# One fused edge-addition-and-maximum instruction per attention head in a four-layer graph network

## The chip, the cores and the metric

The kernel runs on the 8 cores of one Trainium2 chip. Every core works on its own 8 of the 64 graphs, and nothing is exchanged between cores. The metric is the device time in microseconds (us) of the slowest core. Profiles are of one execution, on its slowest core; engines are called PE (TensorE's matmuls), PEld (its weight loads), DVE (VectorE), ACT (ScalarE), POOL (GpSimd) and SP (SyncE).

## The reference, cut to what matters

Each graph has 128 nodes with 256 features and a 128x128 adjacency matrix. Four layers follow one another: layers 0 and 2 are attention with 8 heads, layers 1 and 3 are attention with one head behind a mask. The change touches the two layers with heads:

```python
# layer 0
logits = jnp.einsum('bhqd,bhkd->bhqk', q, k) / np.sqrt(DK)
logits = logits + jnp.log(jnp.clip(adj, ADJ_MIN, None))[:, None, :, :]
attn = jax.nn.softmax(logits, axis=-1)
...
# layer 2
scores = jnp.einsum('bihd,bjhd->bhij', Q, K) / jnp.sqrt(jnp.float32(hd))
soul_bias = a[:, :, None] + c[:, None, :] + b_g
scores = scores + (soul_bias + jnp.log(adjacency + EPS))[:, None, :, :]
attn = jax.nn.softmax(scores, axis=-1)
```

So the same 128x128 edge term is added to the scores of all 8 heads of a graph, and the softmax needs one maximum per node and head.

## The kernel before, in words

The work is cut into items. An item is a pair of graphs (`j` = 0, 1) in one layer with heads; there are 8 of them, `t` = 0 to 7: items 0 to 3 are layer 0, items 4 to 7 are layer 2. The masked layer behind an item follows two items later (`m = t - 2`), and its last part three items later (`m - 1`). The graphs of the head layers are counted by `g = 2 * t + j`, from 0 to 15. The order of every engine's work is written out by hand, engine by engine, and the engines meet at semaphores. In this document stage `t` is what DVE does from the edge addition of graph (`t`, 0) to that of (`t` + 1, 0).

One graph goes through an item like this. PE writes the scores of the 8 heads into `SC` (`pe_scores`, L393), a PSUM tile of 128x8x128 that all graphs share: the scores of the next graph may be written when the semaphore `sum_done` says that these were read. DVE adds the edge term and writes `att` in SBUF (`dve_add_edges`, L936), and takes the 8 maxima of `att`, negated, into `negmax` (`dve_head_max`, L945), which sets `max_done`. ACT takes the exponentials head by head (`act_exps`, L702), with `negmax` as bias and the row sums as a second output, four heads at a time (`hf` = 0, 1). DVE takes the reciprocals of the sums (`dve_reciprocals`, L953), POOL scales `att` by them (`pool_scale`, L1169), PE transposes the scaled heads (`pe_transpose_att`, L409), ACT copies them to SBUF (`act_att`, L710), and PE multiplies them with the values (`pe_attend`, L427).

What lies around the change in a stage, in the order of DVE's queue: edge addition (t, 0); low part of the attention output of the item before, graph 0 (`dve_low_out`, L966, items of layer 0 alone); end of masked item m - 1 (`dve_masked_out`, L1059); low part of the features of masked item m (`dve_masked_low_x`, L1009); head maximum (t, 0); low part of the features of item t + 1 (`dve_low_x`, L901); edge addition (t, 1); reciprocals (t, 0), first half; `dve_low_out` of graph 1; head maximum (t, 1); reciprocals (t, 0), second half; the residual of item t - 1 (`dve_residual`, L974) or, from item 4 on, `dve_add_out` (L1003); the keys of item t + 1 (`dve_keys`, L910); and the rest of the stage. In layer 2 a stage begins with `dve_edge_bias` (L922), which builds the edge term of both graphs, 128x128 each.

PE's queue in the same stage: scores (t, 0); masked products and transposes of m - 1 and m; scores (t, 1); `pe_transpose_x` (L314), which writes `bank_a` after DVE read its last contents in `dve_masked_low_x`; attention (t - 1, 1); `pe_masked_values`; queries of t + 1; `pe_project_out` (needs both `dve_low_out`); keys of t + 1; `pe_masked_spread` (also into `SC`); transposes (t, 0); values of t + 1. ACT casts `xT_hi` (L673) for item t + 1 right before the exponentials (t, 0).

Of the kernel before, what the change touches and what calls it, by code (L numbers as in the profile page):

```python
# [17 lines left out]
ALU = mybir.AluOpType  # L18
ACT = mybir.ActivationFunctionType
AX = mybir.AxisListType  # L20

CORES = 8
G, N, D, H = 64 // CORES, 128, 256, 8
DK = D // H
P = 128
# [6 lines left out]
ITEMS = 2 * PAIRS  # L32
MASKED_AFTER = 2
LAST_POOL_HEADS = H - 2
HALF = H // 2
BOTH = (0, 1)
LAST = ITEMS - 1
# [26 lines left out]
def wait(eng, sem, value):  # L64

    if value > 0:
        eng.wait_ge(sem, value)
# [7 lines left out]
def layer_of(item):  # L75
    return item // PAIRS


def pair_of(item):
    return item % PAIRS  # L80


def exists(item):
    return 0 <= item < ITEMS
# [12 lines left out]
def build(nc, x, adj, weights, fc_rev, smalls, row_consts, out):  # L97
    ctx = ExitStack()
    with ctx:  # L99
        def sb(name, shape, dt=FP32):  # L100
            return ctx.enter_context(nc.sbuf_tensor(name, shape, dt))

        def sem(name):
            return ctx.enter_context(nc.semaphore(name))
# [34 lines left out]
        att = sb("att", [P, 2, H, N])  # L139
        attT = sb("attT", [P, 2, H, N])  # L140
        negmax = sb("negmax", [P, 2, H])
# [30 lines left out]
        SC = ctx.enter_context(nc.psum_tensor("SC", [P, H, N], FP32))  # L172
# [27 lines left out]
        q_ready, q_done, k_ready, k_done = sem("q_ready"), sem("q_done"), sem("k_ready"), sem("k_done")  # L200
        v_ready, v_done = sem("v_ready"), sem("v_done")
        kb_ready, edge_done = sem("kb_ready"), sem("edge_done")
        s_ready, sum_done, max_done = sem("s_ready"), sem("sum_done"), sem("max_done")
        exp_half, rec_half, scale_half = sem("exp_half"), sem("rec_half"), sem("scale_half")
        at_ready, at_done, pv_ready = sem("at_ready"), sem("at_done"), sem("pv_ready")
        last_scale = sem("last_scale")
# [486 lines left out]
        def act_exps(act, n, j, hf):  # L693

            g = 2 * n + j
            if hf == 0:
                act.wait_ge(max_done, g + 1)
                wait(act, rec_half, 2 * (g - 1))
            elif g == 2 * ITEMS - 1:
                act.wait_ge(max_done, g + 2)  # L700
            for s in range(hf * HALF, (hf + 1) * HALF):
                ins = nc.scalar.activation(att[:, j, s, :], att[:, j, s, :], ACT.Exp, bias=negmax[:, j, s:s + 1],  # L702
                                           accum_out=asum[:, j, s:s + 1])
            ins.then_inc(exp_half, 1)

# [153 lines left out]
        def dve_split_w(dve, s):  # L859
            dve.wait_ge(load_w[s], 16)  # L860
            nc.vector.tensor_copy(w_hi[:, s, :, 0:D], w_raw[:, s]).then_inc(w_hi_done[s], 1)
            dve.wait_ge(w_hi_done[s], 1)
            dve_low_w(dve, s)
# [62 lines left out]
        def dve_add_edges(dve, n, j):  # L926
            g = 2 * n + j
            dve.wait_ge(s_ready, g + 1)
            wait(dve, at_ready, g - 1)
            if layer_of(n) == 0:  # L930
                dve.wait_ge(log_done, 1)
                edges = log_adj[:, 0, 2 * n + j, :]
            else:
                dve.wait_ge(edge_done, 2 * pair_of(n) + j + 1)
                edges = edge_b[:, j, :]
            nc.vector.tensor_tensor(att[:, j, :, :], SC[:, :, :], edges.unsqueeze(1).broadcast_to([P, H, N]),  # L936
                                    ALU.add).then_inc(sum_done, 1)

        def dve_head_max(dve, n, j):
            g = 2 * n + j  # L940
            dve.wait_ge(sum_done, g + 1)
            wait(dve, exp_half, 2 * (g - 1))
            parts = [slice(0, HALF), slice(HALF, H)] if g == 2 * ITEMS - 1 else [slice(0, H)]
            for heads in parts:
                nc.vector.tensor_reduce(negmax[:, j, heads], att[:, j, heads, :], AX.X, ALU.max, negate=True)\  # L945
                    .then_inc(max_done, 1)

        def dve_reciprocals(dve, n, j, hf):
            g = 2 * n + j
# [112 lines left out]
        @block.vector  # L1062
        def _(dve):
            nc.vector.memset(warm[:, :], 0.0).then_inc(warm_set, 1)
            dve_split_w(dve, 0)
            for t in range(-1, LAST):
                m = t - MASKED_AFTER
                if exists(t) and layer_of(t) == 1:
                    dve_edge_bias(dve, t)
                if exists(t):  # L1070
                    dve_add_edges(dve, t, 0)
                if exists(t - 1) and layer_of(t - 1) == 0:
                    dve_low_out(dve, t - 1, 0)
                if t == 0:
                    dve_low_x(dve, t + 1)
                if exists(m - 1):
                    dve_masked_reciprocal(dve, m - 1, BOTH)
                    dve_masked_out(dve, m - 1, BOTH)
                    dve_masked_low_x(dve, m, BOTH)
                if exists(t):  # L1080
                    dve_head_max(dve, t, 0)
                if t == 1:
                    dve_low_x(dve, t + 1)
                if m == 0:
                    dve_masked_low_x(dve, m, BOTH)
                if t not in (0, 1):
                    dve_low_x(dve, t + 1)
                if t == 0:
                    dve_gates(dve, 0)
                if exists(t):  # L1090
                    dve_add_edges(dve, t, 1)
                    dve_reciprocals(dve, t, 0, 0)
                if exists(t - 1) and layer_of(t - 1) == 0:
                    dve_low_out(dve, t - 1, 1)
                if t == 1:
                    dve_gates(dve, 1)
                    dve_gates_2(dve)
                if t == -1:
                    dve_low_w(dve, 1)
                    dve_low_w(dve, 2)  # L1100
                if exists(t):
                    dve_head_max(dve, t, 1)
                    dve_reciprocals(dve, t, 0, 1)
                if exists(t - 1):
                    if layer_of(t - 1) == 0:
                        dve_residual(dve, t - 1)
                    else:
                        dve_add_out(dve, t - 1, BOTH)
                dve_keys(dve, t + 1)
                if t == 0:  # L1110
                    dve_row0(dve)
                if exists(t):
                    dve_reciprocals(dve, t, 1, 0)
                if exists(m):
                    dve_masked_logits(dve, m, BOTH)
                if exists(t):
                    dve_reciprocals(dve, t, 1, 1)
                if exists(t - 1) and layer_of(t - 1) == 0:
                    dve_center(dve, t - 1)
                if t == 0:  # L1120
                    dve_low_w(dve, 3)
                    dve.wait_ge(log_done, 2)
                    nc.vector.tensor_scalar(log_adj[:, 1], log_adj[:, 1], row_all[:, R_G:R_ALL], None, ALU.add)\
                        .then_inc(log_const, 1)
                if exists(t - 1) and layer_of(t - 1) == 0:
                    dve_norm(dve, t - 1)
            dve_edge_bias(dve, LAST)
            dve_add_edges(dve, LAST, 0)
            dve_head_max(dve, LAST, 0)
            dve_masked_reciprocal(dve, LAST - 3, BOTH)  # L1130
            dve_masked_out(dve, LAST - 3, BOTH)
            dve_masked_low_x(dve, LAST - 2, BOTH)
            dve_add_edges(dve, LAST, 1)
            dve_reciprocals(dve, LAST, 0, 0)
            dve_head_max(dve, LAST, 1)
            dve_reciprocals(dve, LAST, 0, 1)
            dve_masked_values(dve, LAST - 2)
            dve_add_out(dve, LAST - 1, BOTH)
            dve_reciprocals(dve, LAST, 1, 0)
            dve_reciprocals(dve, LAST, 1, 1)  # L1140
            dve_last_scale(dve)
            dve_masked_high_x(dve, LAST - 1)
            dve_masked_low_x(dve, LAST - 1, BOTH)
            dve_masked_logits(dve, LAST - 2, BOTH)
            dve_add_out(dve, LAST, (0,))
            dve_add_out(dve, LAST, (1,))
            dve_masked_logits(dve, LAST - 1, (0,))
            dve_masked_low_x(dve, LAST, (0,))
            dve_masked_low_x(dve, LAST, (1,))
            dve_masked_logits(dve, LAST - 1, (1,))  # L1150
            dve_masked_reciprocal(dve, LAST - 2, BOTH)
            dve_masked_logits(dve, LAST, (0,))
            dve_masked_logits(dve, LAST, (1,))
            dve_masked_reciprocal(dve, LAST - 1, BOTH)
            dve_masked_out(dve, LAST - 2, BOTH)
            dve_masked_out(dve, LAST - 1, BOTH)
            for j in BOTH:
                dve_masked_reciprocal(dve, LAST, (j,))
            for j in BOTH:
                dve_masked_out(dve, LAST, (j,))  # L1160
# [134 lines left out]
```

## Time and profile before

| | |
|---|---|
| median of 3 runs | 163.22 us (162.3 to 163.75) |
| the profiled execution | 163.57 us, of which the span of its slowest core is 161.8 us |
| spans of the cores | 157.0 us (core 1, mean granted clock 0.986) to 161.8 us (core 7, 0.935) |
| PE, PEld busy | 136.6 and 112.6 us |
| DVE busy | 121.7 us |
| ACT busy | 111.3 us |
| POOL busy | 69.7 us |

The span goes from the first to the last instruction of the slowest core; the execution's time is 1.8 us more. Busy times of an engine are sums of its instructions. All rows below are of core 7. Where two instructions of one engine follow each other without a wait, the second starts a little before the first one's recorded end, so the distance from start to start is what one costs in a queue; "pitch" stands for that distance.

### The profile page before, as it was taken

The page shows a single profiled execution, that of the slowest core. Times are in us where ns is not written, and L with a number is a line of the kernel's source. Part 1 is how long each engine was busy: PE and PEld are TensorE (multiplying, and loading weights), DVE is VectorE, ACT ScalarE, POOL GpSimd, SP SyncE. Part 2 cuts the span into 40 slices and gives each one's busy share as a digit, 9 for nine tenths or more (in the row PEclk, how much of TensorE's full clock was granted, in tenths as well). Part 3 has the DMA queues.
Part 4 walks back from the last instruction along what each step waited for, and adds up shares of the span by engine and source line. Part 5 has one row for each costly group of instructions (what it writes and reads, how often), then busy time and mean ns, then how long its engine had stood idle before and what let it go on. Part 6 is the DMA issues. An engine that isn't in the chain of part 4 may idle for free. (4 is left out here: it accounts for less than half of the span.)

```text
span 161.8 us, 3428 instructions; the slowest of 8 cores (157.0 to 161.8 us)
## 1 busy us (share of the span) xinstructions
PE 136.6 (84%) x1132; PEld 112.6 (70%) x1132; DVE 121.7 (75%) x238; ACT 111.3 (69%) x400; POOL 69.7 (43%) x77
## 2 busy tenths in 40 slices
PE   6398899899838999779967999589988997957982
PEld 1196699589635997569945798369966996836760
DVE  0183564998596849997997879988866976969874
ACT  3139629999925768639881698619985997995770
POOL 1045022993694226615460254632553335468300
PEclk9969659999995699999996999999999999999999
DMA  4999920000000000000000000000000000100005
GB/s 74 279 256 297 297 118 0 0 2 6 0 0 0 4 0 0 0 4 2 0 2 0 4 2 0 0 4 2 0 4 0 0 4 0 67 2 4 0 0 194
DMA packets 2705, 6.59 MB, mean 41 GB/s; under 512 B 256, under 2 KB 1408, under 8 KB 2560
## 3 DMA queue, kind: packets, MB, share of 16 engines
q1 hardware_dynamic: 2544, 6.29, 13.2%
q8 instruction: 9, 0.15, 0.4%
q10 hardware_dynamic: 144, 0.08, 0.2%
q14 instruction: 8, 0.07, 0.1%
HBM read 5.32 MB, written 1.05 MB: 39 GB/s over the span
## 5 line engine op out<-in xcount | busy, mean ns | idle before, releaser
L1169 POOL TENSOR_TENSOR att<-att,rsum 128x512 f32<-128x512 f32 (+1 forms) x32 | 34.1, 1067 | 50.9 <-DVE rsum L953 50.9
L702 ACT ACTIVATE att<-att,negmax 128x128 f32<-128x128 f32 x128 | 49.8, 396 | 3.0 <-DVE negmax L945 3.0
L702 ACT ACTIVATION_READ_ACCUMULATOR att<-att,negmax 128x1 f32 x128 | 24.9, 194 | 0.0
L710 ACT COPY attT<-AT 128x1024 f32<-128x1024 f32 x16 | 16.2, 1012 | 8.8 <-PE AT L409 8.7
L393 PE MATMUL SC<-KBD,QT 64*128 64x256 f32 x128 | 20.5, 442 | 1.3 <-DVE att L936 1.3
L945 DVE TENSOR_REDUCE negmax<-att 128x8 f32<-128x1024 f32 (+1 forms) x17 | 19.5, 1150 | 0.0
L409 PE MATMUL AT<-small,att 128*128 128x128 f32 x128 | 16.8, 274 | 2.8 <-POOL att L1169 2.8
L409 PEld LDWEIGHTS AT<-small,att 128*128 128x128 f32 x128 | 14.2, 141 | 4.1 <-POOL att L1169 4.0
L1191 POOL TENSOR_TENSOR X<-X,row_all 128x512 f32<-128x512 f32 (+1 forms) x9 | 10.3, 1149 | 14.7 <-PE bank_a L314 12.4
L393 PEld LDWEIGHTS SC<-KBD,QT 64*128 64x128 f32 x128 | 12.6, 209 | 5.2 <-issue 4.2
L314 PE MATMUL bank_a<-small,X 128*128 128x128 f32 x56 | 9.8, 302 | 6.8 <-DMA small<-in_smalls 2.7
L314 PEld LDWEIGHTS bank_a<-small,X 128*128 128x128 f32 x56 | 6.9, 152 | 11.4 <-DMA small<-in_smalls 3.6
L936 DVE TENSOR_TENSOR att<-SC,log_adj 128x1024 f32<-128x1024 f32 x8 | 9.7, 1215 | 3.2 <-PE SC L393 3.2
L953 DVE RECIPROCAL rsum<-asum 128x4 f32<-128x4 f32 x32 | 5.6, 174 | 8.0 <-ACT att L702 7.7
L1184 POOL TENSOR_TENSOR X<-X,row_all 128x512 f32<-128x512 f32 x8 | 11.3, 1416 | 0.0
L910 DVE SCALAR_TENSOR_TENSOR KBD<-bank_a,small,head_mask 128x512 f32<-128x512 f32 x14 | 9.7, 737 | 1.4 <-PE bank_a L297 1.4
L427 PE MATMUL bank_d<-attT,V 128*32 128x128 f32 x240 | 10.1, 288 | 0.2 <-issue 0.2
L673 ACT CAST xT_hi<-bank_a 128x512 fp32r<-128x512 f32 x8 | 4.7, 586 | 8.0 <-PE bank_a L314 8.0
L560 PE MATMUL bank_cb<-VX,probT 128*128 128x256 f32 x24 | 7.1, 425 | 3.3 <-DVE edge_b L922 3.3
L936 DVE TENSOR_TENSOR att<-SC,edge_b 128x1024 f32<-128x1024 f32 x8 | 9.7, 1214 | 0.0
L728 ACT CAST mxT_hi<-bank_a 128x512 fp32r<-128x512 f32 x6 | 3.5, 587 | 8.8 <-PE bank_a L314 8.8
L279 PE MATMUL bank_cb<-w_hi,xT_hi 128*128 128x256 f32 (+1 forms) x32 | 9.5, 297 | 0.0
(182 smaller groups left out, 355.9 us busy)
## 6 DMA issues: line engine op xcount, KB each, us to landing
w_raw<-in_weights SPq DMA_DIRECT2D x1, 1280.0 KB, 17.1
w_raw<-in_weights SPq DMA_DIRECT2D x4, 256.0 KB, 6.7
row_all<-in_rows SPq DMA_DIRECT2D x1, 770.5 KB, 13.6
X<-in_x SPq DMA_DIRECT2D x1, 768.0 KB, 10.1
out<-X SPq DMA_DIRECT2D x3, 256.0 KB, 2.2
ADJ<-in_adj SPq DMA_DIRECT2D x1, 512.0 KB, 7.6
fc_raw<-in_fc_rev SPq DMA_DIRECT2D x1, 512.0 KB, 11.5
X<-in_x SPq DMA_DIRECT2D x1, 256.0 KB, 5.7
```

Of the source, the lines that this page charges most:

```text
L314: mm = nc.tensor.transpose(o[:, k * PN + j * N:k * PN + (j + 1) * N], X[:, 2 * pair + j, k * P:(k + 1) * P], ident)
L393: mm = nc.tensor.matmul(SC[:, at:at + HPR, :], QT[feats, m, part], KBD[feats, m, :, part], start=True, stop=True)
L409: mm = nc.tensor.transpose(AT[:, s, :], att[:, j, s, :], ident)
L427: mm = nc.tensor.matmul(attend_bank(n, j)[r * DK:(r + 1) * DK, j * D + m * N:j * D + (m + 1) * N], V[:, n % 2, j, h * DK:(h + 1) * DK], at ...
L702: ins = nc.scalar.activation(att[:, j, s, :], att[:, j, s, :], ACT.Exp, bias=negmax[:, j, s:s + 1], accum_out=asum[:, j, s:s + 1])
L710: nc.scalar.copy(attT[:, j, :, :], AT[:, :, :]).then_inc(at_done, 1)
L910: ins = nc.vector.scalar_tensor_tensor(KBD[:, m, :, :], key_bank(n)[:, m * PN:(m + 1) * PN].unsqueeze(1).broadcast_to([P, HPR, PN]), bcol[ ...
L936: nc.vector.tensor_tensor(att[:, j, :, :], SC[:, :, :], edges.unsqueeze(1).broadcast_to([P, H, N]), ALU.add).then_inc(sum_done, 1)
L945: nc.vector.tensor_reduce(negmax[:, j, heads], att[:, j, heads, :], AX.X, ALU.max, negate=True)\
L1169: nc.gpsimd.tensor_tensor(att[:, j, part, :], att[:, j, part, :], rsum[:, j, part].unsqueeze(2).broadcast_to([P, part.stop - part.start, N ...
L1184: nc.gpsimd.tensor_tensor(xp, xp, row.unsqueeze(1).broadcast_to([P, 2, D]), ALU.add).then_inc(xb_done, 1)
L1191: nc.gpsimd.tensor_tensor(xp, xp, row.unsqueeze(1).broadcast_to([P, len(js), D]), ALU.add)\
```

## The change

The two DVE instructions per graph, a 128x1024 addition and a 128x1024 maximum, are replaced by eight instructions of 128x128, one per head. Each of them adds the edge term to the scores of its head, multiplies by -1, writes the result to `att`, and writes the minimum of the result, which is the negated maximum, to one column of `negmax`. They stand where the addition stood. `max_done` is gone: the exponentials wait for `sum_done`, which now comes with the eighth instruction, and take `att` with a scale of -1. For the last graph, the maximum had been taken in two halves, and is no longer. The wait for the exponentials of the graph before last moves from the maximum to the front of the eight.

```diff
@@ act_exps
             if hf == 0:
-                act.wait_ge(max_done, g + 1)
+                act.wait_ge(sum_done, g + 1)
                 wait(act, rec_half, 2 * (g - 1))
-            elif g == 2 * ITEMS - 1:
-                act.wait_ge(max_done, g + 2)
             for s in range(hf * HALF, (hf + 1) * HALF):
-                ins = nc.scalar.activation(att[:, j, s, :], att[:, j, s, :], ACT.Exp, bias=negmax[:, j, s:s + 1],
+                ins = nc.scalar.activation(att[:, j, s, :], att[:, j, s, :], ACT.Exp, bias=negmax[:, j, s:s + 1], scale=-1.0,
                                            accum_out=asum[:, j, s:s + 1])
@@ dve_add_edges, dve_head_max
-            nc.vector.tensor_tensor(att[:, j, :, :], SC[:, :, :], edges.unsqueeze(1).broadcast_to([P, H, N]),
-                                    ALU.add).then_inc(sum_done, 1)
-
-        def dve_head_max(dve, n, j):
-            g = 2 * n + j
-            dve.wait_ge(sum_done, g + 1)
             wait(dve, exp_half, 2 * (g - 1))
-            parts = [slice(0, HALF), slice(HALF, H)] if g == 2 * ITEMS - 1 else [slice(0, H)]
-            for heads in parts:
-                nc.vector.tensor_reduce(negmax[:, j, heads], att[:, j, heads, :], AX.X, ALU.max, negate=True)\
-                    .then_inc(max_done, 1)
+            for s in range(H):
+                ins = nc.vector.tensor_tensor_reduce(att[:, j, s, :], SC[:, s, :], edges, -1.0, 3.0e38, ALU.add, ALU.min,
+                                                     negmax[:, j, s:s + 1])
+            ins.then_inc(sum_done, 1)
```

In the order of DVE's queue the four lines that call `dve_head_max` are dropped (two in the loop over the stages, two for the last item); nothing else moves.

## Rows read from the trace of the kernel before

**Rows 1.** The page's first part: busy us of each engine, share of the span, instructions.

```profile
PE 136.6 (84%) x1132; PEld 112.6 (70%) x1132; DVE 121.7 (75%) x238; ACT 111.3 (69%) x400; POOL 69.7 (43%) x77
```

**Rows 2.** Stretches 2 and 3: us; busy per engine (instructions); granted clock; DMA share; GB/s.

```profile
47.91:67.36 19.45, 18.04 (x140) 14.92 (x140) 14.90 (x28) 13.13 (x48) 8.98 (x9) 0.82 0.00 1
67.36:84.98 17.62, 14.80 (x139) 12.60 (x138) 15.96 (x32) 12.89 (x50) 7.88 (x8) 1.00 0.01 2
```

**Rows 3.** Waits of the whole span: engine, line, releaser: total us, times, longest.

```profile
ACT att L702 <- DVE negmax L945: 3.0, 4, 1.4
...
PE SC L393 <- DVE att L936: 1.3, 3, 0.6
```

**Rows 4.** DVE in order of time, stage 3: start, us, instruction, [idle before, releaser].

```profile
67.36 1.21 DVE L936 TENSOR_TENSOR att<-SC,log_adj 128x1024 f32<-128x1024 f32 x1
68.50 0.41 DVE L966 TENSOR_TENSOR oT_lo<-bank_d,oT_hi 128x256 fp32r<-128x256 f32 x1
68.83 0.15 DVE L1051 RECIPROCAL prec<-psum 128x2 f32<-128x2 f32 x1
...
69.86 0.68 DVE L1009 TENSOR_TENSOR mxT_lo<-bank_a,mxT_hi 128x512 fp32r<-128x512 f32 x1
70.45 1.21 DVE L945 TENSOR_REDUCE negmax<-att 128x8 f32<-128x1024 f32 x1
...
72.58 1.22 DVE L936 TENSOR_TENSOR att<-SC,log_adj 128x1024 f32<-128x1024 f32 x1
73.71 0.17 DVE L953 RECIPROCAL rsum<-asum 128x4 f32<-128x4 f32 x1
73.80 0.40 DVE L966 TENSOR_TENSOR oT_lo<-bank_d,oT_hi 128x256 fp32r<-128x256 f32 x1
...
76.41 0.69 DVE L974 TENSOR_TENSOR yres<-bank_cb,X 128x512 f32<-128x512 f32 x1 [0.91 <-PE bank_cb L281]
```

**Rows 5.** PE in order of time, stage 3.

```profile
68.72 1.13 PE L393 MATMUL SC<-KBD,QT 64*128 64x256 f32 x8 [0.57 <-DVE att L936]
70.69 0.63 PE L314 MATMUL bank_a<-small,X 128*128 128x128 f32 x4 [0.83 <-DVE mxT_lo L1009]
...
74.78 0.28 PE L279 MATMUL bank_cb<-w_hi,oT_hi 128*128 128x256 f32 x1
```

**Rows 6.** DVE in order of time: the edge terms of item 4 and the addition behind them.

```profile
84.98 0.60 DVE L922 SCALAR_TENSOR_TENSOR edge_b<-bank_cb,node_b,log_adj 128x128 f32<-128x128 f32 x2
85.50 1.21 DVE L936 TENSOR_TENSOR att<-SC,edge_b 128x1024 f32<-128x1024 f32 x1
```

**Rows 7.** ACT in order of time, stage 3: the first of the exponentials.

```profile
71.83 0.41 ACT L702 ACTIVATE att<-att,negmax 128x128 f32<-128x128 f32 x1
72.14 0.19 ACT L702 ACTIVATION_READ_ACCUMULATOR att<-att,negmax 128x1 f32 x1
72.23 0.39 ACT L702 ACTIVATE att<-att,negmax 128x128 f32<-128x128 f32 x1
```

**Rows 8.** DVE in order of time, stage 4.

```profile
87.75 0.88 DVE L1059 SCALAR_TENSOR_TENSOR X<-bank_cb,prec,X 128x256 f32<-128x256 f32 x2 [0.65 <-PE bank_cb L560]
89.34 0.69 DVE L1009 TENSOR_TENSOR mxT_lo<-bank_a,mxT_hi 128x512 fp32r<-128x512 f32 x1 [0.71 <-ACT mxT_hi L728]
```

**Rows 9.** Stage 5 in order of time, DVE, then POOL, then PE.

```profile
106.46 0.88 DVE L1059 SCALAR_TENSOR_TENSOR X<-bank_cb,prec,X 128x256 f32<-128x256 f32 x2 [0.20 <-PE bank_cb L560]
107.63 0.69 DVE L1009 TENSOR_TENSOR mxT_lo<-bank_a,mxT_hi 128x512 fp32r<-128x512 f32 x1 [0.29 <-ACT mxT_hi L728]
...
111.73 1.04 POOL L1169 TENSOR_TENSOR att<-att,rsum 128x512 f32<-128x512 f32 x1 [3.46 <-DVE rsum L953]
...
114.66 1.04 PE L409 MATMUL AT<-small,att 128*128 128x128 f32 x8
```

**Rows 10.** The last item in order of time: DVE's first addition; ACT's exponentials of graph 1.

```profile
135.50 1.22 DVE L936 TENSOR_TENSOR att<-SC,edge_b 128x1024 f32<-128x1024 f32 x1
...
142.09 0.39 ACT L702 ACTIVATE att<-att,negmax 128x128 f32<-128x128 f32 x1
```

More of the change, by code:

```diff
@@ L202, in build @@
         kb_ready, edge_done = sem("kb_ready"), sem("edge_done")
-        s_ready, sum_done, max_done = sem("s_ready"), sem("sum_done"), sem("max_done")
+        s_ready, sum_done = sem("s_ready"), sem("sum_done")
         exp_half, rec_half, scale_half = sem("exp_half"), sem("rec_half"), sem("scale_half")
@@ L1079, in _ @@
                     dve_masked_low_x(dve, m, BOTH)
-                if exists(t):
-                    dve_head_max(dve, t, 0)
                 if t == 1:
@@ L1101, in _ @@
                 if exists(t):
-                    dve_head_max(dve, t, 1)
                     dve_reciprocals(dve, t, 0, 1)
@@ L1128, in _ @@
             dve_add_edges(dve, LAST, 0)
-            dve_head_max(dve, LAST, 0)
             dve_masked_reciprocal(dve, LAST - 3, BOTH)
@@ L1134, in _ @@
             dve_reciprocals(dve, LAST, 0, 0)
-            dve_head_max(dve, LAST, 1)
             dve_reciprocals(dve, LAST, 0, 1)
```

## The prediction

> **What bounds the kernel now.** I read the spans of the cores, then the page's busy times, then the busy times cut into stretches by stage, then the waits, and last the order of time of each engine. No engine is full: PE is busy 84% of the span, DVE 75%, ACT 69% [rows 1]. The stretches say more. Stage 3 lasts 17.62 us, and DVE works 15.96 of them [rows 2]: there the stage is little more than DVE's queue. Stage 2 is longer, 19.45 us, with DVE at 14.90 and the granted clock at 0.82 [rows 2]: part of its matmuls ran at the lower of PE's two levels. The waits show how the queues mesh. PE waits three times for the edge addition to free the scores' tile, 1.3 us in all, and ACT four times for the maxima, 3.0 us in all [rows 3]. In stage 3 one sees the loop: the addition starts at 67.36, PE's scores of the other graph wait 0.57 us for it and start at 68.72, PE's next transposes wait 0.83 us for DVE's low part and start at 70.69, DVE's second addition starts at 72.58, the low part behind it at 73.80, the projection at 74.78, and DVE waits 0.91 us for that before it goes on at 76.41 [rows 4, 5]. DVE and PE wait for each other in turn, and what makes DVE later at one of these hand-overs makes the stage longer.
>
> **What the change removes and adds.** Removed per graph: an addition with a pitch of 1.14 us (67.36 to 68.50) and a maximum of about the same (1.21 us busy, as the addition) [rows 4], together 2.28 us. Added: eight instructions of 128x128, which no row shows. The nearest row is that of the edge terms: 128x128, one stream from PSUM and one from SBUF, two arithmetic steps. Two of them take 0.52 us from the first one's start to the next instruction (84.98 to 85.50), 0.26 us each [rows 6]. From below: additions cost 0.33 us for 256 columns (68.50 to 68.83) and 1.14 for 1024 [rows 4], so 1.05 ns a column and 0.06 fixed, 0.195 us for 128 columns.
>
> Then there is the second output, the minimum. On ACT, an instruction with such an output has a second one behind it that reads it out; it adds 0.09 us of pitch (72.14 to 72.23) [rows 7]. DVE's small instructions cost the same when they wait for nothing: 0.09 us (73.71 to 73.80) [rows 4]. I take 0.26 + 0.09 = 0.35 us per head, by these nearest rows, or 2.8 us per graph. The ends: 0.195 us with no read-out, 1.56 us per graph; and 0.34 (the second of the pair in [rows 6], 0.60 less 0.26) plus 0.17 (a small instruction's full length [rows 4]) with no overlap, 0.51 us or 4.1 us per graph.
>
> The Trainium skill ("VectorE: DVE Perf Modes", section "The TRN2 errata") has a fixed latency paid by every instruction, 120 cycles plus one per column at 0.96 GHz for PSUM sources: 0.258 us for 128 columns, which [rows 6] bear out. By its table eight instructions (2.07 us) would cost less than the pair (2.32 us), and the sum would be that of rival 1. The same page ("Two Vector instructions with no wait between them") counts an operation that also writes its accumulator as two instructions; [rows 7] show that for ACT, no row of before shows it for DVE, and by it the sum is the one below.
>
> With 2.8 us DVE's own work grows by 0.5 us per graph. But more counts where the time falls. The tile of scores, and DVE's queue behind the addition, are free 2.8 - 1.14 = 1.66 us later; the maximum's 1.14 us are won back only later in the queue. Against that, the maxima come earlier. That helps nobody from stage 3 to 6: the exponentials of graph 0 stand behind the cast of the next features, and start without idle time (71.83) [rows 7].
>
> **The walk.** Each stage is counted from its first addition.
>
> - Stage 0: DVE waits for the exponentials between its second addition and the next keys; that covers the growth. Zero.
> - Stages 1 and 2: PE's scores of graph 1 wait for the addition now (two of the three waits of [rows 3]), so they go 1.6 us later, and what follows in PE's queue with them, the projection too; DVE waits for the projection. +1.6 each, 3.2.
> - Stage 3: behind the fused work of graph 0 stand the low part, the masked output and the masked low part, which started at 69.86 with DVE hardly waiting: +1.55 (1.66 less a gap of 0.1). PE's transposes wait for it (70.69 [rows 5]), so the second fused block starts 1.55 late, at 74.13, and ends 2.8 later, at 76.93. A reciprocal (0.09) and the low part (0.4) follow, and the projection can begin at about 77.5 instead of 74.78, where it had 0.6 us of slack (73.80 + 0.40 to 74.78). +1.55 + 1.66 - 0.6 = +2.6.
> - Stage 4: DVE waited 0.65 and 0.71 us in front of the masked output and the low part [rows 8]; they swallow 1.36 and another gap of 0.1, so the second block starts 0.2 late. Then as in stage 3: 0.2 + 1.66 - 0.6 = +1.3.
> - Stages 5 and 6: waits of 0.20 and 0.29 us [rows 9] and gaps of 0.1 are swallowed, second block +1.05. There is no projection here, but the reciprocals of graph 0 stand behind the block: POOL's first scaling moves from 111.73 by 1.05 + 1.66 to 114.45, its second follows at 115.5 and ends at 116.55, and PE's transposes, at 114.66 until now [rows 9], start at 116.65. +2.0 each, 4.0.
> - The last item: fused work from 135.50 to 138.3, masked output and low part to 139.9, second block to 142.7; ACT starts the exponentials of graph 1 at 142.85 instead of 142.09 [rows 10], as the maxima no longer come in halves. +0.75.
>
> Sum: 3.2 + 2.6 + 1.3 + 4.0 + 0.75 = 11.85 us. The profiled execution took 163.57 us (span 161.8), and so would become 175.4; it was 0.35 above the median, so against the median: 163.22 + 11.85 = 175.1, say **175 us**.
>
> Edits that I cost at nothing: the scale of -1 on ACT keeps instruction, columns and count; if each became 0.01 us longer, 128 would make 1.3 us, part of it hidden where ACT idles. The wait for the exponentials now stands ahead of the sums, with all of DVE's queue behind it, but the addition waited already for the transposes of that same graph, which come after them. No DMA or queue of SP is touched; POOL's scalings keep their length.
>
> The same walk at other prices: 1.56 us per graph gives +1.1 us, 2.1 gives +4.5, 3.6 gives +22.8, 4.1 gives +29.8. The steps grow because past some 2 us every stage pays for both blocks.
>
> **The rivals.**
>
> *Rival 1, no read-out, 0.26 us per head, 2.1 us per graph.* DVE's total falls a little. For it: nothing in DVE's rows shows a second instruction. Against it: ACT's do [rows 7]. The walk still loses, 0.9 in each of stages 1 and 2, 1.2 in stage 3, 0.45 in stage 4 and 0.55 in each of 5 and 6: 4.5 us, 168 us. Chance 0.17.
>
> *Rival 2, the read-out waits for the whole of its instruction, or the fused instruction costs more than its nearest row.* 0.45 us per head and more, 186 us at 3.6 us per graph, 193 at 4.1. For it: an instruction that no row shows, and no second row that bounds its start. Against: ACT's read-out does not wait longer [rows 7]. Chance 0.27.
>
> *Rival 3, the other side: the earlier maxima pay.* Place: ACT's four waits for the maxima, in stages 0 to 2, 3.0 us in all [rows 3]. If the block ends well before the maximum did, these shrink, and at most 3.0 us are won; the price is the later release of the scores, +1.1 us at 1.56 us per graph. 163.2 - 3.0 + 1.1 = 161.3 us. It decides only below about 1.6 us per graph, 0.2 us per head, which is the lower end. Chance 0.06, partly within 1%.
>
> My forecast, 2.3 to 3.3 us per graph, has the remaining 0.50.
>
> **How the numbers follow.** The range goes from rival 1 (168) to a little past 3.6 us per graph (187); some 0.1 is left out below it (rival 3 and the cheaper part of rival 1), and 0.1 above. Beyond the price, PE's clock is open: PE waits longer at the scores, and stage 2 shows what lower clock costs (19.45 against 17.62 us [rows 2]); such a stage more or fewer, 1.8 us, lies within the range. Within 1%, about what a measurement of this kernel can tell from no change, is only the lower end of the price, 0.04; faster by over 1%, 0.04; slower, 0.92.
>
> **What would show it.** The pitch of the eight, and whether each has a second instruction, decide among forecast and rivals: 2.8 us from the first start to the next instruction of the queue. PE's scores of graph 1 should wait some 2 us for DVE in stages 1 to 3; stage 3's projection should start some 10 us behind its first fused instruction (7.4 before); in stages 5 and 6 PE's transposes should wait for POOL. ACT should wait for DVE no more than now. The forecast is wrong if the price is off, each 0.1 us per head being worth about 10 us, or if the stages grow by less than both blocks' delay, because a wait that I did not see swallows it.

## The result and the profile after

| | before | after |
|---|---|---|
| median | 163.37 us (162.3 to 163.75, 4 runs) | 165.51 us (165.17 to 166.58, 4 runs) |
| the profiled execution | 163.57 us, span 161.8 | 165.17 us, span 163.4 |
| spans of the cores | 157.0 to 161.8 us | 160.3 to 163.4 us |

The ratio, taken over all eight runs, is 1.0152, with a 95% interval of 1.0084 to 1.0220: slower by some 2.5 us (the medians alone differ by 2.1). The forecast was 175 us with a range from 168 to 187. The sign was right, the size was not.

Stage by stage, from the first addition (or first fused instruction) of each item to that of the next, taking for each stage the shortest of the 8 cores, so that a core with its clock at the lower level in that stage doesn't count (in stage 2 no core kept the upper level throughout, neither before nor after):

```
stage          0     1     2     3     4     5     6   last
before       12.4  16.8  17.8  18.1  18.3  15.0  15.5  26.3
after        12.3  17.3  18.9  18.9  18.9  15.1  15.5  26.2
predicted      0  +1.6  +1.6  +2.6  +1.3  +2.0  +2.0  +0.75
```

The loss lies in stages 1 to 4, +0.5, +1.0, +0.7 and +0.6; stages 5, 6 and the last item, from which 4.75 us were expected, give next to nothing (+0.1 in stage 5). Stage 2 is the least sure: the cores of before lie between 17.8 and 20.2 us there, those of after between 18.9 and 20.1, and the medians differ by 0.9. Cores whose granted clock had the same mean in this stage, 0.91, took 18.41 and 18.45 us before (cores 1 and 0) and 18.85 and 18.87 after (cores 5 and 2), which makes +0.4. (From addition to addition stage 3 of before lasts 18.1 us; the 17.62 of the prediction stop at the edge terms of item 4.)

The busy times answer to [rows 1]; the slowest core is core 2 now. DVE has less to do, 112.2 us against 121.7, in 461 instructions against 238.

```profile
PE 134.5 (82%) x1132; PEld 110.8 (68%) x1132; DVE 112.2 (69%) x461; ACT 111.0 (68%) x400; POOL 69.6 (43%) x77
```

Why, the page's groups of instructions show (count, then busy us in all and mean ns of one, then idle time before them). Each fused instruction has a second one behind it, which reads out the minimum:

```profile
L936 DVE CUSTOM_DVE_ANT_0 att<-SC,log_adj 128x128 f32<-128x128 f32 x64 | 14.1, 283 | 4.0 <-ACT log_adj L763 3.0
L936 DVE DVE_READ_ACCUMULATOR2_ANT negmax<- 128x1 f32 x128 | 10.5, 82 | 0.0
L700 ACT ACTIVATE att<-att,negmax 128x128 f32<-128x128 f32 x128 | 49.8, 397 | 0.3 <-DVE negmax L936 0.3
```

DVE in order of time, stage 3, core 2, answers to [rows 4]:

```profile
68.69 0.28 DVE L936 CUSTOM_DVE_ANT_0 att<-SC,log_adj 128x128 f32<-128x128 f32 x1
68.91 0.08 DVE L936 DVE_READ_ACCUMULATOR2_ANT negmax<- 128x1 f32 x1
68.91 0.28 DVE L936 CUSTOM_DVE_ANT_0 att<-SC,log_adj 128x128 f32<-128x128 f32 x1
...
70.38 0.41 DVE L958 TENSOR_TENSOR oT_lo<-bank_d,oT_hi 128x256 fp32r<-128x256 f32 x1
...
71.75 0.68 DVE L1001 TENSOR_TENSOR mxT_lo<-bank_a,mxT_hi 128x512 fp32r<-128x512 f32 x1
73.86 0.69 DVE L899 TENSOR_TENSOR xT_lo<-bank_a,xT_hi 128x512 fp32r<-128x512 f32 x1 [1.43 <-ACT xT_hi L673]
74.47 0.28 DVE L936 CUSTOM_DVE_ANT_0 att<-SC,log_adj 128x128 f32<-128x128 f32 x1
...
76.25 0.39 DVE L958 TENSOR_TENSOR oT_lo<-bank_d,oT_hi 128x256 fp32r<-128x256 f32 x1
...
78.44 0.69 DVE L966 TENSOR_TENSOR yres<-bank_cb,X 128x512 f32<-128x512 f32 x1 [1.03 <-PE bank_cb L281]
```

The read-out (68.91) starts in the same moment as the next fused instruction. So the eight go from 68.69 to 70.38: 1.69 us per graph, 0.211 per head. That is less than the 2.28 us of the pair and more than the addition's 1.14 alone, by 0.55. PE of the same stretch answers to [rows 5]:

```profile
70.61 1.14 PE L393 MATMUL SC<-KBD,QT 64*128 64x256 f32 x8 [1.12 <-DVE negmax L936]
72.58 0.63 PE L314 MATMUL bank_a<-small,X 128*128 128x128 f32 x4 [0.84 <-DVE mxT_lo L1001]
...
76.69 0.39 PE L279 MATMUL bank_cb<-w_hi,oT_hi 128*128 128x256 f32 x1
76.92 0.28 PE L280 MATMUL bank_cb<-w_lo,oT_hi 128*128 128x256 f32 x1
```

The scores of graph 1 wait 1.12 us for DVE (0.57 before), the masked low part starts 3.06 us into the stage (2.50 before), the transposes 3.89 us (3.33 before), and from the transposes on PE works to the projection's end with one short halt: the projection's second matmul comes 0.23 us behind its first, where it came 0.12 us behind it before. DVE waits for that at the residual, 9.75 us into the stage (9.05 before). The 0.6 us of work that DVE saves per graph turned into waits. Of the waits in the whole span (total us, times, longest), PE's for the scores went from 1.3 to 3.0, and ACT's for the maxima from 3.0 [rows 3] to 0.3 (the last of the groups above); DVE now waits 11.9 us for the sums and 9.3 for the cast (7.7 and 3.4 before).

```profile
DVE rsum L945 <- ACT att L700: 11.9, 11, 3.2
DVE xT_lo L899 <- ACT xT_hi L673: 9.3, 6, 3.0
PE SC L393 <- DVE negmax L936: 3.0, 3, 1.1
```

In most of the runs of the experiments below several cores ran at a lower granted clock, those of the kernel before too (its medians there are 168 to 169 us), so stages are compared as in the table above, each with the shortest of its cores, and the medians, given beside those of before on the same chip, decide nothing by themselves.

### The profile page after: what moved, and what is told of

It reads as the page before. It is cut to its first block and busy times, and to the rows that moved or that the text cites. A ratio compares the mean times of both kernels' runs of the same rounds, so it can differ in the third digit from the quotient of the medians.

```text
span 163.4 us, 3651 instructions; the slowest of 8 cores (160.3 to 163.4 us)
## 1 busy us (share of the span) xinstructions
PE 134.5 (82%) x1132; PEld 110.8 (68%) x1132; DVE 112.2 (69%) x461; ACT 111.0 (68%) x400; POOL 69.6 (43%) x77
## 5 line engine op out<-in xcount | busy, mean ns | idle before, releaser
L393 PE MATMUL SC<-KBD,QT 64*128 64x256 f32 x128 | 20.0, 434 | 3.3 <-DVE negmax L936 3.0
L936 DVE CUSTOM_DVE_ANT_0 att<-SC,log_adj 128x128 f32<-128x128 f32 x64 | 14.1, 283 | 4.0 <-ACT log_adj L763 3.0
L314 PE MATMUL bank_a<-small,X 128*128 128x128 f32 x56 | 9.2, 290 | 7.7 <-DMA small<-in_smalls 2.9
L936 DVE CUSTOM_DVE_ANT_0 att<-SC,edge_b 128x128 f32<-128x128 f32 x64 | 14.1, 286 | 0.0
L945 DVE RECIPROCAL rsum<-asum 128x4 f32<-128x4 f32 x32 | 5.6, 175 | 12.1 <-ACT att L700 11.9
L899 DVE TENSOR_TENSOR xT_lo<-bank_a,xT_hi 128x512 fp32r<-128x512 f32 x8 | 5.5, 691 | 9.4 <-ACT xT_hi L673 9.3
L936 DVE DVE_READ_ACCUMULATOR2_ANT negmax<- 128x1 f32 x128 | 10.5, 82 | 0.0
L681 ACT ACTIVATE QT<-bank_cb,bq 128x256 f32<-128x256 f32 x14 | 5.8, 470 | 6.5 <-PE bank_cb L297 6.5
## 6 DMA issues: line engine op xcount, KB each, us to landing
w_raw<-in_weights SPq DMA_DIRECT2D x1, 1280.0 KB, 17.8
```

The source lines that it names most:

```text
L314: mm = nc.tensor.transpose(o[:, k * PN + j * N:k * PN + (j + 1) * N], X[:, 2 * pair + j, k * P:(k + 1) * P], ident)
L393: mm = nc.tensor.matmul(SC[:, at:at + HPR, :], QT[feats, m, part], KBD[feats, m, :, part], start=True, stop=True)
L936: ins = nc.vector.tensor_tensor_reduce(att[:, j, s, :], SC[:, s, :], edges, -1.0, 3.0e38, ALU.add, ALU.min, negmax[:, j, s:s + 1])
```

## The experiments

**What one head costs.** e6 takes the fused instruction apart, e7 asks why the nearest row was dearer, e5 sets the price that I had predicted.

In e6 the kernel before adds head by head, and its maximum stays. In e7 the edge terms of the kernel before are built with a constant, which leaves one of their terms out. In e5 the changed kernel has a copy behind every fused instruction.

```diff
@@ e6
-            nc.vector.tensor_tensor(att[:, j, :, :], SC[:, :, :], edges.unsqueeze(1).broadcast_to([P, H, N]),
-                                    ALU.add).then_inc(sum_done, 1)
+            for s in range(H):
+                ins = nc.vector.tensor_tensor(att[:, j, s, :], SC[:, s, :], edges, ALU.add)
+            ins.then_inc(sum_done, 1)
@@ e7
-                nc.vector.scalar_tensor_tensor(edge_b[:, j, :], VB[j][:, 3 * N:4 * N], node_b[:, j, 0:1],
+                nc.vector.scalar_tensor_tensor(edge_b[:, j, :], VB[j][:, 3 * N:4 * N], 0.0,
@@ e5
+                ins = nc.vector.tensor_copy(pad[:, s, 0:80], SC[:, s, 0:80])
```

> The kernel before with the addition as eight of 128x128, the maximum kept as it was. Theory 1 (an instruction of 128 columns costs 0.06 us and 1.05 ns per column, and the fused one's second output costs nothing beyond it): 0.20 us each, 1.6 us per graph; the release comes 0.46 us later, so 2 to 2.5 us are lost as in the changed kernel, 165.5 to 166 us, although DVE does more. Theory 2 (128 columns cost 0.26 us as the edge terms do, the fused instruction is cheaper by its own form): 2.1 us per graph and about 168 us.

> The kernel before with a constant 0 in place of the per-node scalar operand in the edge terms (this leaves out the node's own term of layer 2). Theory 1 (the pointer to a scalar per partition is what makes that row dearer than the fused instruction): the pair's pitch goes from 0.26 to 0.20 us each. Theory 2 (it is the form of the instruction): it stays at 0.26. The time is as before in either case.

> The changed kernel with a copy of 80 columns from the scores to a scratch tile behind each fused instruction, which changes no result; the block is to last 2.8 us per graph, the price of the prediction. Theory 1 (the prediction's walk holds and only its price was wrong): 163.3 + 11.85 = 175 us, or 176.5 if stage 4 loses as stage 3 does, 2.6 us, since the waits that were to swallow the delay there belong to a low clock of the core shown. Theory 2 (the walk also overstates what a delay does, because waits that it does not see swallow it): under 170 us.

e6, DVE on core 3, stage 3: eight additions, and the next instruction of the queue.

```profile
66.78 1.66 DVE L937 TENSOR_TENSOR att<-SC,log_adj 128x128 f32<-128x128 f32 x8
68.37 0.40 DVE L967 TENSOR_TENSOR oT_lo<-bank_d,oT_hi 128x256 fp32r<-128x256 f32 x1
```

1.59 us, 0.199 each. The fused instruction with its read-out, 0.211, is thus 0.012 dearer than a plain addition of the same size. The eight additions cost stages 1, 3 and 4 +0.7, +0.5 and +0.3 us (17.4, 18.6 and 18.6), some three quarters of what the changed kernel loses in these three, though the maximum is still there. So a longer block in this place loses time without any fused instruction. (Median 171.42 us, before 168.1.)

e7, DVE on core 2, the two edge terms of item 4 and the addition behind them, as in [rows 6]:

```profile
82.99 0.47 DVE L922 SCALAR_TENSOR_TENSOR edge_b<-bank_cb,log_adj 128x128 f32<-128x128 f32 x2
83.40 1.23 DVE L936 TENSOR_TENSOR att<-SC,edge_b 128x1024 f32<-128x1024 f32 x1
```

0.41 us for two, 0.205 each, against 0.26 with `node_b` as a scalar per partition. The extra 0.055 us of my nearest row belonged to that scalar, which the fused instruction doesn't have. (Median 166.95 us, before 168.1.)

e5, DVE and then PE on core 7, stage 3; then PE's granted clock in two stretches behind (the seventh figure of a row, ahead of the DMA share):

```profile
68.49 0.28 DVE L937 CUSTOM_DVE_ANT_0 att<-SC,log_adj 128x128 f32<-128x128 f32 x1
68.70 0.23 DVE L939 COPY pad<-SC 128x80 f32<-128x80 f32 x1
68.85 0.28 DVE L937 CUSTOM_DVE_ANT_0 att<-SC,log_adj 128x128 f32<-128x128 f32 x1
...
71.36 0.41 DVE L960 TENSOR_TENSOR oT_lo<-bank_d,oT_hi 128x256 fp32r<-128x256 f32 x1
```

```profile
71.58 1.91 PE L394 MATMUL SC<-KBD,QT 64*128 64x256 f32 x8 [2.31 <-DVE pad L939]
```

```profile
71.50:73.50 2.00, 1.91 (x8) 1.17 (x8) 1.81 (x5) 0.00 (x0) 0.00 (x0) 0.57 0.00 0
73.50:75.50 2.00, 1.95 (x21) 1.38 (x21) 0.21 (x1) 0.82 (x3) 0.00 (x0) 0.57 0.03 8
```

With 0.359 us per head, 2.87 per graph, the median is 183.96 us against 168.1, some 16 more; the stages sum to 18 more (+1.1, +2.1, +3.4, +3.6, +2.9, +2.3, +1.6, +1.0). So the waits don't swallow such a price; the walk, with 11.85 us at 2.8, understated it. One part of that is in the rows: behind a wait of 2.31 us PE's eight matmuls took 1.91 us where the changed kernel's take 1.14, and the granted clock stood at 0.57, mostly the lower of its two levels (1.2 GHz). No core of e5 kept the upper level (2.4 GHz) through stage 2 or stage 3 (means of at most 0.84 and 0.92), where in stage 3 all cores of before stood at 1.00; how much of the 18 us this makes was not separated.

**Which block it is.** In e8 only the first graph of an item is fused, in e9 only the second; the other graph keeps addition and maximum where they stood.

```diff
@@ e8; in e9 with j != 1
+            if j != 0:
+                nc.vector.tensor_tensor(att[:, j, :, :], SC[:, :, :], edges.unsqueeze(1).broadcast_to([P, H, N]),
+                                        ALU.add).then_inc(sum_done, 1)
+                return
```

> The fused instructions for the first graph of every item alone; the second graph keeps the 128x1024 addition and the 128x1024 maximum where they stood. Theory 1 (the first block is the one in the hand-over: the scores' tile and DVE's queue up to the masked low part, which PE's transposes wait for, come free 0.55 us later in each of stages 1 to 4): nearly all of the changed kernel's loss stays, +0.5, +0.8, +0.7, +0.6 us in stages 1 to 4, about 2.2 to 2.6 us above the kernel before. Theory 2 (my prediction's walk: both blocks count, the second one delays the projection): about half of it, +1.2 us.

> The fused instructions for the second graph of every item alone; the first graph keeps the addition and the maximum. Theory 1: the second block hides behind PE's masked values and queries, and DVE's queue before the residual has a wait of 0.9 us that swallows 0.55: within 0.5 us of the kernel before. Theory 2: about +1.2 us.

e9: 16.7, 18.0, 18.3 and 18.4 us in stages 1 to 4, that is 0, +0.2, +0.1 and +0.1; median 167.84 us against 168.12 of before. e8: 17.3 in stage 1, the full +0.5, and 19.0 in stage 2; from stage 3 on every core of its profile had a low clock, and where the granted clock of a stage is the same, 0.81, it takes 19.9 against 19.3 of e9 in stage 3 and 19.9 against 19.7 in stage 4. Its median is 171.95 us, the ratio to before 1.0269 (0.9994 to 1.0544). The loss hangs on the first block, as the first theory said; the second is nearly free. e8's own size stays unsure.

**What the first block holds up.** Two things wait for its end: the scores' tile, and DVE's queue. e1 releases the first four heads early. e2, e3 and e4 put the masked low part ahead in the queue: in the changed kernel, in the kernel before, and together with e1's release.

```diff
@@ e1, dve_add_edges
+                if s == HALF - 1:
+                    ins.then_inc(half_done, 1)
@@ e1, pe_scores
-            wait(pe, sum_done, g)
+            wait(pe, half_done, g)
...
+            for half in range(2):
+                if half:
+                    wait(pe, sum_done, g)
+                for m in range(KT):
@@ e2, e3, e4
                     dve_add_edges(dve, t, 0)
+                if exists(m - 1):
+                    dve_masked_low_x(dve, m, BOTH)
                 if exists(t - 1) and layer_of(t - 1) == 0:
                     dve_low_out(dve, t - 1, 0)
...
                     dve_masked_out(dve, m - 1, BOTH)
-                    dve_masked_low_x(dve, m, BOTH)
```

> The changed kernel, but PE may write the scores of the first four heads of the next graph once the first four fused instructions are done, and the other four after all eight (PE's score matmuls are put in that order). Theory 1 (the loss is a hand-over that comes 0.55 us later, 1.69 against 1.14 us of addition; in stages 1 and 2 PE's scores wait for it): stages 1 and 2 come back to what they were, 2 x 0.55 us; stages 3 and 4 hang on DVE's masked low part, which stands behind the block in DVE's own queue, and keep their loss: 164.4 us where the changed kernel has 165.5. Theory 2 (the release of the scores' tile doesn't matter, the loss is all in DVE's queue): 165.5 us.

> The changed kernel with one move in DVE's queue: the masked low part stands right behind the fused block of graph 0, ahead of the low part of the attention output and the masked output. Theory 1 (in stages 3 and 4 PE's transposes wait for the masked low part, and DVE then idles 1.43 us for the next features): the two steps that are moved back fall into that idle time; the masked low part comes up to 1.37 us earlier in stage 3, of which PE can use 0.9 (its scores end at 71.7), 0.6 in stage 4, 0.25 in stage 5: 1.7 us less, 163.8 us. Theory 2 (DVE's order is not what holds PE): 165.5 us.

> The same move in the kernel before. Theory 1: the maximum stands between the masked low part and the next features there, and fills what would be idle time; the two moved steps then come on top, the low part of the next features starts when it did (72.0 against 71.97 in stage 3), and the time stays at 163.3 us. Rival (the order was bad whatever the instructions): 1 to 2 us less, as in the fused kernel.

> Both edits, the release by halves and the masked low part first, in the changed kernel. Theory 1: 1.1 and 1.7 us add up, and in stage 3 the scores that end earlier add some 0.5: 162 to 162.7 us, below the kernel before. Theory 2: no more than the better of the two alone.

e1: stages 1, 3 and 4 take 17.2, 18.9 and 18.9 us; nothing is won but 0.1 (median 171.88 us, before 168.06). Stage 2 takes 19.4 us on its shortest core, whose clock was lower than that of the changed kernel's shortest (0.83 against 0.91), and shows no gain either. That says little about the tile, since the release undid itself. PE on core 4, scores of graph 1 in stage 1, and scores that waited for nothing:

```profile
31.80 1.88 PE L395 MATMUL SC<-KBD,QT 64*128 64x256 f32 x8
...
42.88 1.14 PE L395 MATMUL SC<-KBD,QT 64*128 64x256 f32 x8
```

The matmuls use 64 rows each (64*128), and where all may start, two start in the same moment, one of each half: 1.14 us. Where one half starts early, its matmuls run alone and the other's follow alone: 1.88 us at a granted clock of 1.00, and the end is where it was but for 0.1 us.

e2, e3 and e4: 19.7, 19.6 and 19.7 us in stage 4, 16.0 in stage 5 and 16.5 in stage 6, 0.8 to 1.3 more per stage than the kernel that each was made from (medians 174.62, 173.53 and 173.8 us, before 168.06). Where a gain was in question all three lose. e2, PE's transposes of stages 3 and 4, core 4, and the masked low part of stage 4:

```profile
67.76 0.66 PE L314 MATMUL bank_a<-small,X 128*128 128x128 f32 x4 [0.75 <-DVE X L1051]
...
87.46 0.66 PE L314 MATMUL bank_a<-small,X 128*128 128x128 f32 x4 [1.64 <-DVE X L1051]
```

```profile
85.34 0.69 DVE L1001 TENSOR_TENSOR mxT_lo<-bank_a,mxT_hi 128x512 fp32r<-128x512 f32 x1 [0.80 <-ACT mxT_hi L726]
```

The transposes of item t + 1 need `X` too: the masked output of m - 1 writes the same pair of graphs. Now they wait for that, and in stage 4 DVE stands 0.80 us in front of the low part with the masked output behind it. Both must come before the transposes; what doesn't have to is the low part of the attention output (0.33 us of pitch) and the masked reciprocal (0.24). e10 moves these two in the changed kernel, e11 in the kernel before.

```diff
@@ e10, e11
+                if exists(m - 1):
+                    dve_masked_reciprocal(dve, m - 1, BOTH)
                 if exists(t):
                     dve_add_edges(dve, t, 0)
-                if exists(t - 1) and layer_of(t - 1) == 0:
+                if t == 1:
                     dve_low_out(dve, t - 1, 0)
...
-                    dve_masked_reciprocal(dve, m - 1, BOTH)
                     dve_masked_out(dve, m - 1, BOTH)
...
+                if t != 1 and exists(t - 1) and layer_of(t - 1) == 0:
+                    dve_low_out(dve, t - 1, 0)
                 if t not in (0, 1):
                     dve_low_x(dve, t + 1)
```

> The changed kernel with two instructions taken out from between the first block and the masked low part: the low part of the attention output of graph 0 (0.33 us of pitch) goes behind the masked low part, into the 1.43 us that DVE waits before the low part of the next features, and the masked reciprocal (0.24 us) goes ahead of the block. Nothing else changes. Theory 1 (what counts is the time from the start of the first block to the masked low part): stages 3 and 4 become 0.5 us shorter each, stage 2 up to 0.3 us, in all 1.0 to 1.4 us less than the changed kernel, about 1 us above the kernel before. Theory 2 (what counts is DVE's work in the stage, which does not change): no difference from the changed kernel.

> The same two moves in the kernel before (the low part goes behind the maximum of graph 0, ahead of the low part of the next features, where DVE waits 0.30 us). Theory 1: PE's transposes start 0.5 us earlier in stages 3 and 4, but the maximum stands in the gap, so DVE wins only its wait of 0.30 us before the low part; the projection, which follows PE's transposes and not the second block, comes up to 0.5 us earlier: 0.6 to 1.0 us less than the kernel before. Theory 2: no difference from the kernel before.

e10: stages 3 and 4 take 18.3 and 18.4 us, 0.6 and 0.5 less than the changed kernel, with the same work on DVE; stages 1 and 2 stay (17.3 and 18.9). In stage 2 I had expected up to 0.3, and nothing came: PE's transposes there follow the scores and do not wait for the masked low part. Median 170.58 us, before 168.12. In stages 3 and 4 that is the first theory's number; the second theory, no difference, falls. PE and then DVE in stage 3, core 4, which begins at 63.00:

```profile
64.90 1.13 PE L393 MATMUL SC<-KBD,QT 64*128 64x256 f32 x8 [1.18 <-DVE negmax L936]
66.29 0.63 PE L314 MATMUL bank_a<-small,X 128*128 128x128 f32 x4 [0.25 <-DVE mxT_lo L1001]
```

```profile
65.46 0.68 DVE L1001 TENSOR_TENSOR mxT_lo<-bank_a,mxT_hi 128x512 fp32r<-128x512 f32 x1
66.06 0.41 DVE L958 TENSOR_TENSOR oT_lo<-bank_d,oT_hi 128x256 fp32r<-128x256 f32 x1
```

The transposes come 3.29 us into the stage, as in the kernel before (3.33).

e11 misses: median 169.09 us against 168.12, ratio 1.0028 (0.9944 to 1.0112). PE in stage 3, core 7:

```profile
67.78 0.64 PE L427 MATMUL bank_d<-attT,V 128*32 128x128 f32 x16 [0.83 <-DVE oT_lo L966]
```

I had put the low part behind the maximum, and PE's attention of graph 1 waits for it: what the transposes won was lost one matmul group later, and more: stages 3 and 4 take 18.5 and 19.2 us, 0.4 and 0.9 above before. e12 puts it ahead of the maximum; e13 is e12 with e9's fused second graph.

```diff
@@ e12, e13
                     dve_masked_low_x(dve, m, BOTH)
+                if exists(t - 1) and layer_of(t - 1) == 0:
+                    dve_low_out(dve, t - 1, 0)
                 if exists(t):
                     dve_head_max(dve, t, 0)
```

> The kernel before with the masked reciprocal ahead of the addition of graph 0 and the low part of the attention output of graph 0 directly behind the masked low part, ahead of the maximum (in the run before it stood behind the maximum, and PE's attention of graph 1 waited 0.83 us for it). Theory 1 (the way from the start of the first block to PE's transposes sets stages 3 and 4): the transposes start some 0.5 us earlier, stages 3 and 4 become 0.4 to 0.6 us shorter each, about 1 us less than the kernel before in all. Theory 2 (DVE's work in the stage sets it): no difference from the kernel before.

> The same order with the fused instructions for the second graph alone. Theory 1: as the run with this order and no fused instruction, within 0.3 us in each of stages 3 and 4, since the second block is not on that way: about 0.5 to 1 us less than the kernel before. Theory 2: 0.6 us of DVE's work less in every stage, so 1 us or more less than the run with this order alone.

e12: stage 3 takes 17.6 us, 0.5 less than before, as the first theory said; stage 4 stays at 18.3, where that theory had 0.4 to 0.6 less. PE's transposes in stage 3, core 4 (begins at 63.33), and DVE in stage 4 (begins at 80.93):

```profile
66.05 0.63 PE L314 MATMUL bank_a<-small,X 128*128 128x128 f32 x4 [0.24 <-DVE mxT_lo L1009]
```

```profile
82.34 0.88 DVE L1059 SCALAR_TENSOR_TENSOR X<-bank_cb,prec,X 128x256 f32<-128x256 f32 x2 [0.21 <-PE bank_cb L560]
83.50 0.69 DVE L1009 TENSOR_TENSOR mxT_lo<-bank_a,mxT_hi 128x512 fp32r<-128x512 f32 x1 [0.29 <-ACT mxT_hi L728]
```

The transposes of stage 3 start 2.72 us into it (3.33 before). In stage 4 the freed time goes into two waits: the masked product on PE and the cast on ACT come no earlier, so the low part starts at 2.57 us where it started at 2.65. e13 takes 17.7 and 18.4 us: the second block is nearly free here too. Medians: 171.41 us (e12) and 167.79 (e13), before 168.89; e13's ratio is 0.9928 (0.9832 to 1.0024). With stage 2 left aside (18.3 and 18.1 us on the shortest core, before 17.8), the stages of e12 sum to 0.6 us less than those of the kernel before, and those of e13 to 0.4 less; neither is shown to beat it in device time.

## Why the prediction was wrong

**The price per head is the step that failed**: "0.26 + 0.09 = 0.35 us per head ... or 2.8 us per graph". It is 0.211, 1.69 per graph. Both terms were off. The 0.26 came from a row with a scalar per partition; with a constant it is 0.205 (e7), and the lower end of the working, 0.195 from the slope of the additions, was all but exact (0.199, e6). The 0.09 came from ACT's read-out; DVE's lies fully beside the next instruction.

The Trainium skill ("VectorE: DVE Perf Modes", section "Two Vector instructions with no wait between them") counts an operation that writes its accumulator as two instructions. The trace agrees on the count, 128 read-outs for 128 fused instructions, and shows the price: the second, 82 ns long, adds 0.01 us. The estimate by the figures of the Trainium skill ("VectorE: DVE Perf Modes", section "The TRN2 errata"), 0.258 us for 128 columns, which I said [rows 6] bear out, is above the pitch that both rows without the scalar show, 0.199 and 0.205, and below the length that is recorded for one such instruction, 0.28.

**The walk**, at the price measured, names stages 1 to 3 rightly and comes out low. A block longer by 0.55 us gives, by its own steps, 0.55 in each of stages 1 and 2, 0.4 in stage 3 and nothing after, 1.5 in all (an estimate by the walk), where the ratio says 2.5 and the stages sum to 2.9. Point by point:

- Stage 0, zero: right at this price (12.3 us), wrong at 2.87, +1.1 (e5).
- Stages 1 and 2, PE's scores wait by the growth of the block: the rows show it, 0.57 to 1.12 us in stage 3 too, and in stage 1 the wait grew from 0.24 to 0.80 us on all 8 cores. Stage 1's +0.5 is that: DVE itself waits there 0.62 us right behind the block, for the next features, and 1.35 us for the projection (0.16 before; core 3 of after, core 1 of before), so that it is PE which carries the delay. Stage 2 gives +0.4 at the same clock and +1.0 between the shortest cores; what the clock, low in this stage in both kernels ([rows 2], 0.82), has to do with the rest wasn't separated.
- Stage 3, DVE's queue up to the masked low part delays PE's transposes: right, +0.56, and shown by e10 and e12. That the second block delays the projection by another 1.06 fails at this price, where it adds 0.1: the second low part ends at 76.64, PE's first matmul of the projection starts at 76.69, and the second follows 0.1 us later than it would without a halt. In e9 and in e13, where the second block alone is fused, stage 3 is 0.1 us longer than without it, with the same halt. At 2.87 the step doesn't fail: in e5 PE waits 0.74 us for that low part in front of the projection, and the stage takes 3.6 us more.
- Stage 4, DVE's waits of "0.65 and 0.71 us in front of the masked output and the low part" that "swallow 1.36": wrong. Those waits were of core 7 alone, whose masked product ran at the lower clock, 1.89 us against 1.10 on core 1 (PE, core 7 and then core 1, before):

```profile
85.83 1.89 PE L560 MATMUL bank_cb<-VX,probT 128*128 128x256 f32 x4 [1.67 <-DVE edge_b L922]
```

```profile
82.21 1.10 PE L560 MATMUL bank_cb<-VX,probT 128*128 128x256 f32 x4 [1.68 <-DVE edge_b L922]
```

Core 1 of before has no wait of even 0.1 us there, like the other six, and the stage grew by 0.6. DVE on core 1 of before (the stage begins at 81.87), and on core 2 of after (87.58):

```profile
84.52 0.69 DVE L1009 TENSOR_TENSOR mxT_lo<-bank_a,mxT_hi 128x512 fp32r<-128x512 f32 x1
```

```profile
90.65 0.68 DVE L1001 TENSOR_TENSOR mxT_lo<-bank_a,mxT_hi 128x512 fp32r<-128x512 f32 x1
```

2.65 us into the stage and 3.07: of the 0.55 only 0.13 is swallowed, and the second block adds the same 0.1 at the projection as in stage 3.

- Stages 5 and 6, +2.0 each through POOL: didn't come. The waits of 0.20 and 0.29 us [rows 9] did swallow all but 0.1 of the 0.55 (in stage 6, which I took to be like stage 5, the first of them was 0.71 before), the masked output of stage 5 has no wait in after, and POOL's two scalings now follow each other without a gap where there was one of 0.59 us, so that PE's transposes come 9.76 us into the stage instead of 9.66 (core 1 of before). DVE, POOL and PE on core 2, stage 5 (begins at 106.48):

```profile
108.42 0.88 DVE L1051 SCALAR_TENSOR_TENSOR X<-bank_cb,prec,X 128x256 f32<-128x256 f32 x2
```

```profile
113.87 2.11 POOL L1156 TENSOR_TENSOR att<-att,rsum 128x512 f32<-128x512 f32 x2 [4.16 <-DVE rsum L945]
```

```profile
116.24 1.04 PE L409 MATMUL AT<-small,att 128*128 128x128 f32 x8
```

- The last item, +0.75: nothing, 26.3 and 26.2 us.
- The scale of -1 on ACT, nothing: right, 397 ns an exponential against 396.

**The rivals.** Rival 1 had the lower price for the right reason in part (the read-out costs nothing) and with 0.26 still too much: 168 us. Rival 3's price, below 1.6 us per graph, was nearly met, and ACT's waits did vanish (3.0 to 0.3 us), but nothing came of it: the earlier maxima only let ACT wait elsewhere, and DVE's waits for ACT's sums grew from 7.7 to 11.9 us.

**The other signs.** PE's scores were to wait some 2 us for DVE: 1.12 in stage 3. Stage 3's projection was to start some 10 us behind the first fused instruction: 8.0 (76.69 - 68.69). ACT was to wait for DVE no more than before: so it was. "Each 0.1 us per head being worth about 10 us": from 0.211 to 0.359 the stages grew by some 15 us (18 less 2.9), so the number held, but in part by luck: between these two prices the walk itself gives some 11 us (an estimate, 1.5 at the one and 12.8 at the other), and e5 has the lower clock on top.

## What to carry to other kernels

Price an instruction that no row shows by a row with the same operands, and not only the same shape: a scalar from memory and a read-out that hides behind its neighbour made up 0.14 of my 0.35 us. Merging two instructions whose first one releases somebody saves work and delays the release; look for what the other engine needs next, as the path from the first block to PE's transposes here, and take off that path what need not be there, before counting the engine's busy time. And look at a wait on more than one core before calling it slack.

## What the runs showed of the hardware

- A fused DVE instruction with a minimum as second output was followed by a read-out of 82 ns that started together with the next instruction: 0.211 us of pitch per 128x128 against 0.199 for a plain addition (e6).
- A scalar per partition from SBUF made a 128x128 instruction 0.055 us longer than a constant (0.26 against 0.205, e7).
- Matmuls of 64 rows ran two at a time when both halves were free to start, and eight took 1.14 us; with one half released ahead they took 1.88 (e1, both at a granted clock of 1.00).
- Behind a wait of 2.31 us (e5) PE's granted clock stood at 0.57 for the next 4 us; in the same place, behind 1.12 us, it stayed at 1.00 in the changed kernel.
